# GpSimd's softmax normalisation: from a product of two tensors to a product with two scalars

## The chip, the cores and the metric

The kernel runs on 8 cores of one Trainium2 chip, one program on all of them, each core with one image of the batch and with no traffic between cores. The metric is device time in microseconds (us) of the slowest core. In a core TensorE (PE; its weight loads are PEld) multiplies matrices, VectorE (DVE), ScalarE (ACT) and GpSimd (POOL) work on tensors, and SyncE (SP) issues most of the transfers. Each engine runs its own list of instructions in the order in which it was written; semaphores are the only order between engines.

## The reference

Two blocks of attention follow each other on an image of 512 channels and 32 x 32 = 1024 pixels (8 images, one for each core). Cut to what matters:

```
layer 0:  xn  = group_norm(x, 32 groups) * gn_w + gn_b
          q, k, v = split(qkv_w @ xn + qkv_b)            # 8 heads of 64 channels
          w   = softmax(q^T k / sqrt(64), axis=-1)       # 1024 x 1024 for each head
          x   = (x + proj_w @ (w v) + proj_b) / sqrt(2)
layer 1:  the same attention without the norm, with its own weights
          x   = x + proj(softmax(q k^T / sqrt(64)) v)
```

The softmax divides each row of exponentials by the row's sum. That division is the operation that the change touches.

## The kernel before

**Units and steps.** A head's 1024 x 1024 scores are cut into 8 blocks of 128 rows. One block of one head is a *unit* `u`: 128 partitions (rows) by 1024 columns. The 8 heads are worked in 4 pairs, and a *step* is one block of rows of both heads of a pair, so two units. A layer has 32 steps and 64 units, the kernel 128 units.

**What happens to a unit.** PE computes its scores into one of three PSUM buffers (`ps_scores`, L344). DVE takes the negated maximum of each row (L571). ACT makes the exponentials into SBUF (`probs`, L454) and the sum of each row with them. DVE takes the reciprocal of the sums into one column of `row_inv` (L576). POOL multiplies the whole unit by that column, in place (L750): this is the instruction that changes. DVE transposes the unit in blocks of 32 x 32 (`turn`, L587), and after each fourth unit SP issues 16 transfers that complete the transposition (`shuffle`, L265). PE later multiplies the turned probabilities with the values (L375, called `pv` in the tables), ACT keeps the result in a rounded and a full copy (`o_hi` L479, `o_sum` L480), POOL subtracts the two (`o_lo`, L766), PE projects (L390) and DVE adds the projection to the running image (L597). The last four units of each layer are turned by PE instead (L360).

**Split numbers.** The projections work on values that are split into a rounded part and the rest of it. For each piece of the weights ACT rounds (L511) and POOL subtracts (`rest_w`, L760). The projections of the image to keys and queries stand at L312, those to values at L326.

**Order.** Two tables set the order by hand. `schedule(layer)` lists, for each step, what PE does after the scores of the next step: projections, `pv`, output projections. `WEIGHTS` says at the end of which step a piece of the weights is split. All small products of PE go through two PSUM banks in turn (`ps_small`); PE waits until the engine that reads a bank has freed it (`small_free`, taken in the helper at L284), and a projection to values also waits until both of its weight pieces are split.

In each step POOL multiplies the two units of the step, then makes `o_lo` if there is one, then splits a weight piece if the table has one for the step. DVE in a step takes the maximum of the first unit, the reciprocal of the unit before, turns the unit before that one, adds projections, takes the maximum of the second unit, the reciprocal of the first, and turns the last unit of the step before. The two waits by which DVE and POOL hold each other are these:

```
# DVE, inverse(layer, u)
nc.vector.reciprocal(row_inv[:, u % 8:u % 8 + 1], row_sum[:, u % 2:u % 2 + 1]).then_inc(inv_ready, 1)
# POOL, scale_probs(layer, u)
pool.wait_ge(inv_ready, 1).then_inc(inv_ready, -1)
# DVE, turn(layer, u)
dve.wait_ge(probs_ready, 2 * layer * STEPS + u + 1)
```

Of the kernel before, what the change touches and what calls it, by code (L numbers as in the profile page):

```python
# [7 lines left out]
ALU = mybir.AluOpType  # L8
# [3 lines left out]
P = 128  # L12
# [71 lines left out]
def build(nc, x, w, b, gn, pb, y):  # L84
    C, T = x.shape
# [8 lines left out]
    with ExitStack() as ctx:  # L94
        def sb(name, shape, dt=F32):
            return ctx.enter_context(nc.sbuf_tensor(name, shape, dt))

        def sem(name):
            return ctx.enter_context(nc.semaphore(name))
# [33 lines left out]
        row_inv = sb("row_inv", [P, 8])  # L133
# [8 lines left out]
        probs_ready = sem("probs_ready")  # L142
# [40 lines left out]
        def hi_count(layer, half, c):  # L183

            return (2 * layer + half) * KC + c + 1
# [5 lines left out]
        def first_w(n):  # L191

            return pt[0][:].rearrange("p c a h i -> p (c a h i)")[:, n * BANK:(n + 1) * BANK].rearrange("p (k m) -> p k m", k=KC)

        def w_tile(kind, pair, part):

            if kind == "v":
                return wv[:, part, :, pair % 2 * P:(pair % 2 + 1) * P]
            return wo[pair % 2][:, part] if kind == "o" else wt[kind][:, part]

        def passes(layer):

            used = [found for found in WEIGHTS if found[1] < PAIRS or layer + 1 < LAYERS]
            return [(len(WEIGHTS) * layer + n, *found) for n, found in enumerate(used)]
# [13 lines left out]
        def probs_of(layer, u):  # L218

            if u < 4 * SHUFFLED:  # L220
                return probs[u % 3][:]
            g = layer * QUARTERS + u // 4
            return blocks[g % 3][:].rearrange("p j h b i -> p (j h b i)")[:, u % 4 * T:(u % 4 + 1) * T]
# [516 lines left out]
        @block.gpsimd  # L740
        def _(pool):
            def own(instruction):

                instruction.then_inc(pool_own, 1)
                pool.wait_ge(pool_own, 1).then_inc(pool_own, -1)

            def scale_probs(layer, u):

                pool.wait_ge(inv_ready, 1).then_inc(inv_ready, -1)  # L749
                nc.gpsimd.tensor_tensor(probs_of(layer, u), probs_of(layer, u), row_inv[:, u % 8:u % 8 + 1].to_broadcast([P, T]), ALU.mult).then_inc(probs_ready, 1)  # L750

            def rest_x(layer, half, c, source):

                pool.wait_ge(x_hi, hi_count(layer, half, c))
                nc.gpsimd.tensor_tensor(xs[:, LO, c, halves[half]], source[:, c, halves[half]], xs[:, HI, c, halves[half]].bitcast(F32), ALU.subtract).then_inc(x_split[half][0], 1)

            def rest_w(kind, pair, source):

                pool.wait_ge(w_hi, 1).then_inc(w_hi, -1)
                own(nc.gpsimd.tensor_tensor(w_tile(kind, pair, LO), source, w_tile(kind, pair, HI).bitcast(F32), ALU.subtract))  # L760
                pool.sem_inc(w_ready[kind], 1)

            def rest_o(quarter):

                pool.wait_ge(o_out, 1).then_inc(o_out, -1)  # L765
                nc.gpsimd.tensor_tensor(o_lo[:, quarter % 2, :], o_sum[:, quarter % 2, :], o_hi[:, quarter % 2, :].bitcast(F32), ALU.subtract).then_inc(o_split, 1)  # L766

            def inverse_root():

                pool.wait_ge(var_ready, 1).then_inc(var_ready, -1)  # L770
                nc.gpsimd.tensor_tensor(rstd[:], rstd[:], power[:], ALU.pow).then_inc(rstd_ready, 1)

            per_group = C // GROUPS
            own(nc.gpsimd.memset(ident[:], 0.0))
            nc.gpsimd.affine_select(out=ident[:], in_=ident[:], compare_op=ALU.not_equal, fill=1.0, base=0, pattern=[[-1, P]], channel_multiplier=1)
            own(nc.gpsimd.memset(averager[:], 1.0 / per_group))
            by_group = averager[:].rearrange("p (g m) -> p g m", m=per_group)
            own(nc.gpsimd.affine_select(out=by_group, in_=by_group, compare_op=ALU.is_ge, fill=0.0, base=0,
                                        pattern=[[-per_group, P // per_group], [0, per_group]], channel_multiplier=1))
            nc.gpsimd.affine_select(out=by_group, in_=by_group, compare_op=ALU.is_ge, fill=0.0, base=per_group - 1,  # L780
                                    pattern=[[per_group, P // per_group], [0, per_group]], channel_multiplier=-1).then_inc(const_ready, 1)
            own(nc.gpsimd.memset(power[:], -0.5))
            inverse_root()
            for n, (kind, pair) in enumerate(FIRST_W[:2]):
                rest_w(kind, pair, first_w(n))
            for half in range(2):
                for c in range(KC // 2):

                    pool.wait_ge(x_ready[0], 1).then_inc(x_ready[0], -1)
                    rest_x(0, half, c, raw)  # L790
            for n, (kind, pair) in enumerate(FIRST_W[2:]):
                rest_w(kind, pair, first_w(2 + n))
            for layer in range(LAYERS):
                before = []
                for step in range(STEPS):
                    scale_probs(layer, 2 * step)
                    scale_probs(layer, 2 * step + 1)
                    for key in before:
                        if key[0] == "pv":
                            rest_o(key[2])  # L800
                    for n, kind, pair, at in passes(layer):
                        if at == step:
                            rest_w(kind, pair, stage[n % 2][:])
                            pool.sem_inc(stage_used[n % 2], 1)
                    before = steps[layer][step]
                for key in before + END_A:
                    if key[0] == "pv":
                        rest_o(key[2])
                if layer + 1 < LAYERS:
                    for c in range(KC // 2):  # L810
                        rest_x(layer + 1, 0, c, acc)
                for key in END_B:
                    rest_o(key[2])
                if layer + 1 < LAYERS:
                    for c in range(KC // 2):
                        rest_x(layer + 1, 1, c, acc)
# [38 lines left out]
```

## Time and profile before

| what | value |
|---|---|
| median of 3 runs | 502.15 us (501.71 to 503.05) |
| the profiled execution's own time | 501.81 us |
| its span on the slowest core, first to last instruction | 500.1 us (core 5) |
| spans of the 8 cores | 493.7 to 500.1 us |
| granted TensorE clock, mean of each core | 0.984 to 0.992 |
| busy: PE, DVE, POOL, ACT | 450.7, 372.7, 318.6, 252.3 us |
| the changed instruction, 128 times | 1.89 us each |

The span is 1.7 us shorter than the execution's time; what lies around it does not belong to any engine's instructions. The engines work side by side, so their busy times add up to far more than the span. An engine's idle time counts only if the engine that sets the end waits behind it.

### The profile page before, as it was taken

To read this page: it belongs to the slowest core of one execution; us is meant where nothing else is said; L and a number is where in the kernel's file an instruction comes from. 1 tells how busy PE (TensorE), PEld (TensorE's weight loads), DVE (VectorE), ACT (ScalarE), POOL (GpSimd) and SP (SyncE) were. 2 spreads that over 40 slices of the span, in tenths; PEclk is the share of its full clock that TensorE was granted. 3 is DMA by queue.
4 is the path that set the end of the run, shared out by engine and by line. 5 is a ranking of instruction groups with operands and counts; after the bars stand their busy time and mean duration, and the time that the engine had idled before them with its cause. 6 is when DMAs were issued, how large, how long until landed. Compare 5 with 4: busy or idle time off the path is not lost. (4 is left out here: it accounts for less than half of the span.)

```text
span 500.1 us, 8504 instructions; the slowest of 8 cores (493.7 to 500.1 us)
## 1 busy us (share of the span) xinstructions
PE 450.7 (90%) x2756; PEld 293.7 (59%) x2756; DVE 372.7 (75%) x496; ACT 252.3 (50%) x437; POOL 318.6 (64%) x211
## 2 busy tenths in 40 slices
PE   0389999999999999987889999999999999988995
PEld 0257767666565665544776776765556556544584
DVE  3675776888888895989465577688888888688842
ACT  1535565545545554545334656545554555444464
POOL 1444776877766884877432477787876687477641
PEclk9999999999999999989899999999999999998899
DMA  8400599999998999999700059899898787577763
GB/s 193 102 1 1 99 175 192 206 176 177 209 186 190 156 201 178 184 189 207 147 2 1 0 118 212 164 194 203 183 200 182 174 184 178 117 177 167 178 170 116
DMA packets 139691, 76.08 MB, mean 152 GB/s; under 512 B 10112, under 2 KB 134016, under 8 KB 139648
## 3 DMA queue, kind: packets, MB, share of 16 engines
q1 hardware_dynamic: 135904, 68.73, 66.1%
q10 hardware_dynamic: 3744, 6.82, 9.0%
q8 instruction: 22, 0.36, 0.3%
q14 instruction: 21, 0.17, 0.2%
HBM read 10.51 MB, written 2.10 MB: 25 GB/s over the span
## 5 line engine op out<-in xcount | busy, mean ns | idle before, releaser
L750 POOL TENSOR_TENSOR probs<-probs,row_inv 128x1024 f32<-128x1024 f32 x120 | 226.8, 1893 | 122.4 <-POOLq L749 69.9
L571 DVE TENSOR_REDUCE neg_max<-ps_scores 128x1 f32<-128x1024 f32 x128 | 155.0, 1213 | 79.1 <-DVEq L570 78.6
L454 ACT ACTIVATE probs<-ps_scores,neg_max 128x1024 f32<-128x1024 f32 x120 | 133.9, 1116 | 136.6 <-ACTq L450 136.2
L587 DVE STREAM_TRANSPOSE probs_blocks<-probs 128x1024 f32<-128x1024 f32 x120 | 147.0, 1225 | 6.9 <-POOL probs L750 6.9
L344 PE MATMUL ps_scores<-k_heads,q_heads 64*128 64x512 f32 x512 | 130.4, 628 | 14.5 <-ACT probs L454 7.5
L375 PE MATMUL ps_small<-probs_t,v_pixels 128*64 128x256 f32 x1024 | 118.8, 386 | 3.9 <-issue 3.1
L375 PEld LDWEIGHTS ps_small<-probs_t,v_pixels 128*64 128x64 f32 x1024 | 73.7, 138 | 39.8 <-issue 5.8
L344 PEld LDWEIGHTS ps_scores<-k_heads,q_heads 64*128 64x128 f32 x512 | 44.7, 187 | 65.7 <-issue 46.8
L390 PEld LDWEIGHTS ps_small<-o_hi,w_o 128*128 128x128 f32 x256 | 44.5, 193 | 41.3 <-issue 41.3
L390 PE MATMUL ps_small<-o_hi,w_o 128*128 128x256 f32 x256 | 62.8, 310 | 1.2 <-PEq L284 1.1
L312 PE MATMUL ps_small<-xs,w_k 128*128 128x512 f32 x192 | 49.9, 408 | 7.5 <-DVE xs L669 6.0
L326 PEld LDWEIGHTS ps_small<-w_v,xs 128*128 128x128 f32 x384 | 47.0, 191 | 8.8 <-issue 8.6
L597 DVE TENSOR_TENSOR acc<-ps_small,acc 128x512 f32<-128x512 f32 x64 | 42.4, 663 | 12.9 <-DVEq L595 12.7
L326 PE MATMUL ps_small<-w_v,xs 128*128 128x256 f32 x384 | 49.1, 285 | 2.1 <-PEq L284 2.1
L312 PEld LDWEIGHTS ps_small<-xs,w_k 128*128 128x128 f32 x192 | 35.9, 194 | 19.6 <-DVE xs L669 7.4
L312 PE MATMUL ps_small<-xs,w_q 128*128 128x512 f32 x192 | 46.8, 392 | 0.0
L312 PEld LDWEIGHTS ps_small<-xs,w_q 128*128 128x128 f32 x192 | 35.3, 188 | 10.0 <-issue 3.0
L390 PE MATMUL ps_small<-o_lo,w_o 128*128 128x256 f32 x128 | 36.5, 285 | 0.0
L766 POOL TENSOR_TENSOR o_lo<-o_sum,o_hi 128x256 fp32r<-128x256 f32 x32 | 23.6, 739 | 15.9 <-POOLq L765 15.9
L390 PEld LDWEIGHTS ps_small<-o_lo,w_o 128*128 128x128 f32 x128 | 24.9, 194 | 0.0
L454 ACT ACTIVATION_READ_ACCUMULATOR probs<-ps_scores,neg_max 128x1 f32 x120 | 23.1, 192 | 0.0
L479 ACT ACTIVATE o_hi<-ps_small,bias 128x256 fp32r<-128x256 f32 x32 | 15.0, 468 | 14.6 <-ACTq L477 14.6
(64 smaller groups left out, 246.6 us busy)
## 6 DMA issues: line engine op xcount, KB each, us to landing
probs_t<-probs_blocks SPq DMA_DIRECT2D x480, 128.0 KB, 3.4
w_stage<-w ACTq DMA_DIRECT2D x26, 256.0 KB, 5.4
acc<-x SPq DMA_DIRECT2D x8, 256.0 KB, 6.0
probs_t<-w SPq DMA_DIRECT2D x4, 256.0 KB, 9.2
y<-acc SPq DMA_DIRECT2D x4, 256.0 KB, 3.0
y<-acc SPq DMA_DIRECT2D x8, 128.0 KB, 1.9
w_stage<-w SPq DMA_DIRECT2D x2, 256.0 KB, 5.9
bias<-b SPq DMA_DIRECT2D x1, 12.0 KB, 7.7
```

The source lines that it names most:

```text
L312: last = nc.tensor.matmul(out[:], wt[kind][:, wl, k, :], xs[:, xl, k, halves[half]], start=n == 0, stop=n == len(terms) - 1)
L326: last = nc.tensor.matmul(out[:, i * 256:(i + 1) * 256], xs[:, xl, k, pixels], wv[:, wl, k, :], start=m == 0, stop=m == len(terms) - 1)
L344: last = nc.tensor.matmul(ps_s[(first + h) % SLOTS][:, halves[half]], qs[rows, p % 2, qb * P:(qb + 1) * P], ks[rows, p % 2, halves[half]], ...
L375: last = nc.tensor.matmul(out[h * D:(h + 1) * D, 0:256], vst[:, p, c, h * D:(h + 1) * D], pt[quarter % 2][:, c, :, h, :].rearrange("p a (b ...
L390: last = nc.tensor.matmul(out[:, i * 256:(i + 1) * 256], wo[p % 2][:, wl, 2 * part + i, :], o[:, quarter % 2, :], start=n == 0, stop=n == 2)
L454: nc.scalar.activation(probs_of(layer, u), ps_s[n % SLOTS][:], ACT.Exp, bias=neg_max[:, u % 2:u % 2 + 1], accum_out=row_sum[:, u % 2:u % 2 ...
L479: nc.scalar.activation(o_hi[:, quarter % 2, :], ps_m[n][:, 0:256], ACT.Identity, bias=bias_at(layer, p, 2))
L571: nc.vector.tensor_reduce(neg_max[:, u % 2:u % 2 + 1], ps_s[(2 * layer * STEPS + u) % SLOTS][:], AX_X, ALU.max, negate=True).then_inc(max_ ...
L587: done = nc.vector.transpose(blocks[g % 3][:, :, u % 2, u // 2 % 2, :], probs_of(layer, u).rearrange("p (j i) -> p j i", i=QUAD))
L597: add = nc.vector.tensor_tensor(at, ps_m[n][:].rearrange("p (c q) -> p c q", c=2), at, ALU.add)
L750: nc.gpsimd.tensor_tensor(probs_of(layer, u), probs_of(layer, u), row_inv[:, u % 8:u % 8 + 1].to_broadcast([P, T]), ALU.mult).then_inc(pro ...
L766: nc.gpsimd.tensor_tensor(o_lo[:, quarter % 2, :], o_sum[:, quarter % 2, :], o_hi[:, quarter % 2, :].bitcast(F32), ALU.subtract).then_inc( ...
```

## The change

POOL's multiplication gets another instruction. Before, it is a product of two tensors, where the second one is a single column of `row_inv` read again for each of the 1024 columns. After, it is an operation on one tensor with two scalars: each row is multiplied by its own scalar from `row_inv`, and then by the constant 1.0.

```
             def scale_probs(layer, u):
 
                 pool.wait_ge(inv_ready, 1).then_inc(inv_ready, -1)
-                nc.gpsimd.tensor_tensor(probs_of(layer, u), probs_of(layer, u), row_inv[:, u % 8:u % 8 + 1].to_broadcast([P, T]), ALU.mult).then_inc(probs_ready, 1)
+                nc.gpsimd.tensor_scalar(probs_of(layer, u), probs_of(layer, u), row_inv[:, u % 8:u % 8 + 1], 1.0, ALU.mult, ALU.mult).then_inc(probs_ready, 1)
```

The lists of PE, DVE and ACT stay the same, and no instruction of POOL moves. This is POOL's list early in a layer, from the steps in which the weights of the values and of the first output projection (`w_o`) are split; a row that stands for several instructions in a row ends with their number:

```order
-L750 TENSOR_TENSOR probs<-probs,row_inv 128x1024 x4
+L750 TENSOR_SCALAR probs<-probs,row_inv 128x1024 x4
 L760 TENSOR_TENSOR w_v<-w_stage,w_v 128x4x128
-L750 TENSOR_TENSOR probs<-probs,row_inv 128x1024 x2
+L750 TENSOR_SCALAR probs<-probs,row_inv 128x1024 x2
 L760 TENSOR_TENSOR w_v<-w_stage,w_v 128x4x128
-L750 TENSOR_TENSOR probs<-probs,row_inv 128x1024 x2
+L750 TENSOR_SCALAR probs<-probs,row_inv 128x1024 x2
 L760 TENSOR_TENSOR w_o<-w_stage,w_o 128x512
```

Each L750 is replaced where it stood, and the two pieces of `w_v` keep two multiplications between them.

## Rows read from the trace of the kernel before

**Rows 1.** The page's part 1: busy us, share of the span, instructions.

```profile
PE 450.7 (90%) x2756; PEld 293.7 (59%) x2756; DVE 372.7 (75%) x496; ACT 252.3 (50%) x437; POOL 318.6 (64%) x211
```

**Rows 2.** Busy time by stretch: us, then each engine's busy us.

```profile
core 5: us, PE busy (x) PEld busy (x) DVE busy (x) ACT busy (x) POOL busy (x), PEclk, DMA share, GB/s
90.17:228.25 138.08, 130.77 (x799) 79.23 (x798) 116.28 (x154) 71.79 (x129) 103.00 (x65) 0.99 1.00 185
```

**Rows 3.** The same stretch, line 750 alone.

```profile
90.17:228.25 138.08, 83.17 (x44) 0.99 1.00 185
```

**Rows 4.** PE's waits: total us, times, longest us.

```profile
PE ps_scores L344 <- ACT probs L454: 7.5, 4, 1.9
PE ps_scores L344 <- ACT q_heads L462: 3.5, 4, 0.9
PE ps_small L375 <- issue: 3.1, 1, 3.1
PE ps_small L326 <- PEq L284: 2.1, 4, 0.8
PE ps_scores L344 <- issue: 1.8, 2, 0.9
```

**Rows 5.** All waits of DVE for POOL in the attention stages.

```profile
DVE probs_blocks L587 <- POOL probs L750: 6.9, 8, 1.4
```

**Rows 6.** POOL's groups, shapes apart: count, busy us, mean ns, idle before.

```profile
L750 POOL TENSOR_TENSOR probs<-probs,row_inv 128x1024 f32<-128x1024 f32 x120 | 226.8, 1893 | 122.4 <-POOLq L749 69.9 <-POOLq L765 32.3 <-POOLq L759 20.2
L766 POOL TENSOR_TENSOR o_lo<-o_sum,o_hi 128x256 fp32r<-128x256 f32 x32 | 23.6, 739 | 15.9 <-POOLq L765 15.9
...
L760 POOL TENSOR_TENSOR w_o<-w_stage,w_o 128x512 fp32r<-128x512 f32 x8 | 10.2, 1276 | 0.0
...
L778 POOL TENSOR_SCALAR_AFFINE_SELECT averager<-averager 128x128 f32<-128x128 f32 x1 | 0.3, 349 | 0.2 <-POOLq L745 0.2
...
L775 POOL TENSOR_SCALAR_AFFINE_SELECT ident<-ident 128x128 f32<-128x128 f32 x1 | 0.3, 292 | 0.3 <-POOLq L745 0.3
L774 POOL MEMSET ident<- 128x128 f32 x1 | 0.2, 204 | 0.3 <-POOLq L849 0.3
...
L782 POOL MEMSET power<- 128x4 f32 x1 | 0.1, 101 | 0.0
```

**Rows 7.** Timeline from 69 us: start us, us, engine, line, [idle before].

```profile
69.30 0.63 ACT L511 ACTIVATE w_v<-w_stage 128x512 fp32r<-128x512 f32 x1
...
72.12 1.89 POOL L750 TENSOR_TENSOR probs<-probs,row_inv 128x1024 f32<-128x1024 f32 x1 [2.10 <-POOLq L759]
...
73.98 1.28 POOL L760 TENSOR_TENSOR w_v<-w_stage,w_v 128x512 fp32r<-128x512 f32 x1
...
75.68 3.10 PE L326 MATMUL ps_small<-w_v,xs 128*128 128x256 f32 x24 [0.31 <-PEq L284]
```

**Rows 8.** Timeline from 85.9 us, the same columns.

```profile
85.93 1.89 POOL L750 TENSOR_TENSOR probs<-probs,row_inv 128x1024 f32<-128x1024 f32 x1 [2.93 <-POOLq L765]
...
88.46 1.28 POOL L760 TENSOR_TENSOR w_k<-w_stage,w_k 128x512 fp32r<-128x512 f32 x1
...
90.17 3.74 POOL L750 TENSOR_TENSOR probs<-probs,row_inv 128x1024 f32<-128x1024 f32 x2 [0.43 <-POOLq L749]
90.56 0.15 DVE L576 RECIPROCAL row_inv<-row_sum 128x1 f32<-128x1 f32 x1
...
92.10 1.25 DVE L587 STREAM_TRANSPOSE probs_blocks<-probs 128x1024 f32<-128x1024 f32 x1 [1.38 <-POOL probs L750]
...
93.84 1.21 DVE L571 TENSOR_REDUCE neg_max<-ps_scores 128x1 f32<-128x1024 f32 x1
...
95.17 1.12 ACT L454 ACTIVATE probs<-ps_scores,neg_max 128x1024 f32<-128x1024 f32 x1 [3.19 <-ACTq L450]
...
96.33 0.28 PE L390 MATMUL ps_small<-o_hi,w_o 128*128 128x256 f32 x1
...
96.63 0.47 ACT L480 ACTIVATE o_sum<-ps_small,bias 128x256 f32<-128x256 f32 x1
...
97.36 0.83 PE L326 MATMUL ps_small<-w_v,xs 128*128 128x256 f32 x5 [0.75 <-PEq L284]
```

## The prediction

> **What bounds the kernel now.** The page's busy times come first: PE is busy for 450.7 of 500.1 us, DVE for 372.7, POOL for 318.6 [rows 1]. POOL carries the changed instruction, but it is the third engine, so its busy time alone says nothing. The table by stretches follows, over the middle of layer 0: from 90.17 to 228.25 us PE is busy for 130.77 of 138.08 us, 95%, and POOL for 103.00, 75% [rows 2]. So PE sets the pace, and a faster POOL gives back only what PE loses while it waits, at the end of some chain, for POOL. The list of PE's waits is what matters therefore, and each wait has to be followed back to see whether a multiplication of line 750 stands in it.
>
> In that list [rows 4] PE waits for exponentials four times (7.5 us). That wait runs through scores, row maximum and exponential, and PE itself started the chain; no POOL instruction stands in it. The waits for fresh queries (3.5 us, and 1.8 us put down to "issue" at the same place of a pair) run from PE through one ACT instruction and back. The one wait of 3.1 us of a `pv` is for transfers at the end of layer 0. What is left is line 326, the projection to values: 2.1 us in four waits, two in each layer. Both kinds end at POOL, though the list names only the helper that takes the bank.
>
> The first kind is in the timeline at 75.68 us, where PE idles for 0.31 us [rows 7]. This projection needs both pieces of `w_v`. ACT has rounded the second by 69.93, but POOL begins its subtraction only at 73.98, right behind the multiplication that started at 72.12, and ends it at 75.26; 0.42 us later PE goes on. The bank itself had been free for long.
>
> The second kind is at 97.36 us, where PE idles for 0.75 us [rows 8]. It waits for the bank that ACT frees with `o_sum`, at 97.10. ACT was late because the exponential at 95.17 came first, that one waited for the maximum at 93.84, and DVE was late with it because its transposition, ready to go behind the reciprocal (90.56 + 0.15), waited 1.38 us for POOL until 92.10. POOL was late because of a multiplication at 85.93, then `o_lo`, the subtraction at 88.46, and the wanted multiplication at 90.17, one behind the other. Two multiplications stand in that chain.
>
> DVE waits for POOL eight times in all, 6.9 us [rows 5]. Two of them are the one of 1.38 us and its like in layer 1. Behind the other six (4.1 us together) PE has work of its own for as long as it takes DVE and ACT to catch up, so they cost nothing. The sum bears this out: in the stretch of [rows 2] PE idles for 138.08 - 130.77 = 7.31 us. Two of the four waits for exponentials (3.75 on average by their total) and three for queries (half of 3.5 + 1.8, 2.65) fall into it, which with the 0.75 makes 7.15, so nearly all idle time is named.
>
> **The change part by part.** It removes 128 products of two tensors of 1.893 us and puts 128 operations on one tensor in their place. No other instruction, wait or transfer is added or moved. Its one unknown is X, the time of the new instruction: the trace has no such operation on POOL. Bounds come from POOL's groups [rows 6].
>
> From below: a fill reads nothing. It takes 101 ns for 4 columns and 204 ns for 128, so 0.83 ns a column. 1024 columns give 0.85 us and 0.10 us of start, X = 0.95.
>
> Near by: products of two full tensors take 739 ns for 256 columns and 1276 ns for 512, so 2.10 ns a column behind a start of 0.20 us. The present multiplication comes to (1893 - 202) / 1024 = 1.65 ns a column; its second operand is one column read over and over. The selections have one tensor as input and do several things to each column: 292 and 349 ns for 128 columns. With the same start of 0.20 us that is 0.70 to 1.15 ns a column, X = 0.92 to 1.38.
>
> From above: without any start the slower selection is 2.73 ns a column, X = 2.79. And if each of the two multiplications cost what the one costs now, X = 3.79.
>
> I take X = 1.1 us, between the fill and the selections, since both are, like the new instruction, without a second tensor. POOL's spans can be rough, but the two multiplications back to back in [rows 8] take 3.74 us together, so 1.89 is also their true spacing.
>
> The saving is then 0.79 us for each multiplication. At the first place one multiplication stands in the chain, more than 0.31, so the wait goes. At the second place two stand in it, 1.58 us, so DVE's 1.38 goes, and `o_sum` ends at 97.10 - 1.38 = 95.72; PE's work before it ends at 96.33 + 0.28 = 96.61, so 0.89 us are to spare and the 0.75 go. For this DVE must come 0.75 earlier, for which 0.38 for each multiplication are enough: the whole gain is there from X = 1.51 down, and below that X doesn't matter. What is late next is PE's wait for queries, which starts from PE's own work and moves forward with it.
>
> At the ends of the layers four multiplications stand close together, but the wait that [rows 4] has there, 3.1 us in layer 0, is for transfers, so I count nothing.
>
> The sum: four waits, 2.1 us by [rows 4]. The profiled execution took 501.81 us (span 500.1); less 2.1 that is 499.7. It lay 0.34 below the median of 502.15, so for the median 500.0 us.
>
> What POOL gains beside this, 128 x 0.79 = 101 us of its 318.6, lands in its own idle time.
>
> The Trainium skill has two rules that bear on X. GPSIMD Engine Reference, "Engine selection", says that an operation with one input runs at about line rate there, which is on the side of a short X, as the fill's row is. The same page, "Elementwise — side-by-side cycle accounting", speaks against the change: it gives about 1.8 cycles for an element as the best that a tight loop reaches, whatever its inputs. By that page's clock of 1.2 GHz, X would be an estimated 1.74 us with the rows' start, the saving 0.15, and the whole gain 2 x (0.15 + 0.30) = 0.9 us.
>
> **The rivals.**
>
> *The second tensor is not what costs.* What POOL pays for a second operand may be little: the present instruction, with a repeated column, is already at 1.65 ns against 2.10 for two full tensors. Take X halfway between 1.51 and now, 1.70: the saving is 0.19, the first place gives 0.19, the second 0.38, both layers 1.14, so 501.0 us; at X = 1.89 nothing, 502.15. For it: two multiplications are asked for, not one. Against it: the selections do as much and stay at 1.15 ns or less.
>
> *The gain of layer 0 is taken back at its end.* PE waits there 3.1 us for transfers [rows 4]. If those are held by the transfer engines rather than by the transposition that starts them, PE only waits longer, and layer 0's 1.06 us are lost: 501.1 us. For it: the transfer engines are at a share of 1.00 over the stretch [rows 2]. Against it: transfers start when DVE has transposed a fourth unit, and DVE moves forward with PE.
>
> *POOL becomes the bound.* This is the side that is slower. In the stretch of [rows 2, 3] POOL has 138.08 / 44 = 3.14 us for each multiplication, and its other work takes (103.00 - 83.17) / 44 = 0.45. From X = 2.69 on POOL has no gap left, DVE's transpositions wait, and everything behind them. At X = 2.79 that is 0.10 x 128 = 13 us, 515; at 3.79 it is 1.10 x 128 = 141 us, 643. For it: a pair of scalar operations could be done by a general loop. Against it: 2.79 supposes no start time at all, and a fill's two rows show one.
>
> **How the numbers follow.** About 0.3% (1.5 us) is what a measurement of this kernel tells from no change, since its three runs lie within 1.3 us; faster means below 500.6, slower above 503.7. The forecast (X up to 1.51 and both layers' waits given back) gets 0.56. It lies 0.6 us beyond the bound, so about four fifths of it count as faster, the rest as the same. The second tensor that costs little gets 0.17, nearly all of it the same; the gain taken back in layer 0 gets 0.14, most of it the same; POOL as the bound gets 0.10, slower; 0.03 remain for a larger gain by a luckier granted clock of the slowest core. That is 0.52 faster, 0.37 the same, 0.11 slower. The likeliest case's own range is 499.0 to 501.0: the runs before scatter by 0.4 below and 0.9 above their median. With the first two rivals the range is 499.0 to 502.7, the upper end being no gain and half a microsecond of scatter; what it leaves out is POOL as the bound and the tails.
>
> **What would show it.** The new line 750 near 1.1 us and POOL's busy time near 218 us; DVE's wait for POOL of 6.9 us at or near zero; PE's 2.1 us of waits at line 326 gone, while its waits for exponentials and queries and its busy time stay; and the later stages of each layer about 1.1 us earlier after the second place. A line 750 above 1.51 would make it wrong in size, one above 2.69 in sign. So would a wait of the `pv` at the end of layer 0 that has grown by a microsecond, with a short line 750.

## The result and the profile after

The change makes the kernel faster: **498.27 us** (median) against 502.15 before. The ratio is 0.992, with a 95% interval of 0.990 to 0.994, so 4 us less (2.9 to 5.1). A second measurement on another chip, with more runs, gave medians of 497.82 against 501.49; its ratio is 0.9935 (0.991 to 0.996), by which 3.3 us less. The forecast was 500.0 us with a range of 499.0 to 502.7; the first result lies 0.7 us below that range, and the gain is well over the 2.1 us that had been counted. In four of the runs below, all on one chip, the cores of die 0 had a lower granted clock in every execution, so of these only the spans of die 1's cores are compared.

From the page of the kernel after (slowest core, core 6), the busy times and three groups that answer to [rows 1, 5, 6] (behind the counts: busy us, mean ns of one | idle time before them):

```profile
PE 448.8 (90%) x2756; PEld 294.0 (59%) x2756; DVE 371.8 (75%) x496; ACT 252.0 (51%) x437; POOL 221.4 (45%) x211
L750 POOL TENSOR_SCALAR probs<-probs,row_inv 128x1024 f32<-128x1024 f32 x120 | 135.1, 1126 | 207.3 <-POOLq L749 108.9
L587 DVE STREAM_TRANSPOSE probs_blocks<-probs 128x1024 f32<-128x1024 f32 x120 | 146.9, 1224 | 0.0
L326 PE MATMUL ps_small<-w_v,xs 128*128 128x256 f32 x384 | 49.0, 285 | 0.0
```

X, the one unknown, came out at 1.126 us, where 1.1 was taken. POOL's busy time fell by 97 us. DVE's 6.9 us of waiting for POOL ahead of its transpositions are gone, and so is PE's idle time ahead of line 326. PE's waits on the slowest core (total us, times, longest) keep the other rows of [rows 4] as they were:

```profile
PE ps_scores L344 <- ACT probs L454: 7.4, 4, 1.8
...
PE ps_small L375 <- issue: 4.0, 2, 3.4
PE ps_scores L344 <- ACT q_heads L462: 3.5, 4, 0.9
PE ps_scores L344 <- issue: 1.8, 2, 0.9
```

Line 326 has no row any more. The wait of a `pv` (L375) for transfers at the end of layer 0 is the only one of these rows that is not steady; it differs by core in both kernels. PE's list has more rows, at the start and the ends of the layers, which [rows 4] and the prediction's "What is left is line 326" pass over. One of them, `PE ps_small L390 <- PEq L284: 1.1, 4, 0.4`, names the same helper as line 326; on core 5 it reads the same in both kernels.

The two places of the prediction, in the timeline of the kernel after on core 5, the core of [rows 7, 8]. The first place:

```profile
71.91 1.14 POOL L750 TENSOR_SCALAR probs<-probs,row_inv 128x1024 f32<-128x1024 f32 x1 [3.62 <-POOLq L759]
...
73.00 1.27 POOL L760 TENSOR_TENSOR w_v<-w_stage,w_v 128x512 fp32r<-128x512 f32 x1
73.14 1.99 PE L344 MATMUL ps_scores<-k_heads,q_heads 64*128 64x512 f32 x8
...
75.06 1.69 PE L326 MATMUL ps_small<-w_v,xs 128*128 128x256 f32 x12
```

The subtraction starts 1.09 us behind the start of the multiplication, where it was 1.86 [rows 7], and ends at 74.27, well before PE is through with the scores. The second place:

```profile
85.35 1.12 POOL L750 TENSOR_SCALAR probs<-probs,row_inv 128x1024 f32<-128x1024 f32 x1 [4.63 <-POOLq L765]
...
88.85 1.12 POOL L750 TENSOR_SCALAR probs<-probs,row_inv 128x1024 f32<-128x1024 f32 x1 [0.46 <-POOLq L749]
...
90.03 1.23 DVE L587 STREAM_TRANSPOSE probs_blocks<-probs 128x1024 f32<-128x1024 f32 x1
...
94.55 0.47 ACT L480 ACTIVATE o_sum<-ps_small,bias 128x256 f32<-128x256 f32 x1
...
95.72 0.28 PE L390 MATMUL ps_small<-o_hi,w_o 128*128 128x256 f32 x1
...
95.84 1.84 PE L326 MATMUL ps_small<-w_v,xs 128*128 128x256 f32 x14
```

The transposition follows its reciprocal without a wait (1.38 us before), and `o_sum` ends at 95.02, 0.82 us before PE takes the bank.

**Where the time came from.** The two kernels have the same 2756 matmuls of PE in the same order, so the starts of the same matmuls can be laid beside each other, here core 5 of each. What a place gives is how far the kernel after is ahead at the group of matmuls behind it, less how far it was ahead at the group in front of it. At the second place these are the rows of the kernel before, then of the kernel after:

```profile
95.64 0.39 PE L390 MATMUL ps_small<-o_hi,w_o 128*128 128x256 f32 x1
...
100.40 1.99 PE L344 MATMUL ps_scores<-k_heads,q_heads 64*128 64x512 f32 x8
```

```profile
95.04 0.39 PE L390 MATMUL ps_small<-o_hi,w_o 128*128 128x256 f32 x1
...
98.81 1.99 PE L344 MATMUL ps_scores<-k_heads,q_heads 64*128 64x512 f32 x8
```

Before, 4.76 us lie between the two starts, after 3.77, which is 0.99 less. Away from the starts and the ends of the layers there are five such places:

| place, by the time of before | us gained up to its first matmul | us gained up to the group behind | idle time listed before |
|---|---|---|---|
| 75.68, L326, layer 0 | 0.38 | 0.36 | 0.31 |
| 97.36, L326, layer 0 | 0.91 | 0.99 | 0.75 |
| 183.82, L312, layer 0 | 0.30 | 0.39 | 0.14, not listed |
| 312.06, L326, layer 1 | 0.38 | 0.36 | 0.31 |
| 333.75, L326, layer 1 | 0.92 | 0.99 | 0.76 |
| sum | 2.89 | 3.09 | 2.1 in the four listed |

The second sum is what counts, since the first matmuls behind a wait still move against their neighbours. Over the middles of the two layers (40 to 209 and 246 to 444 us of before) the kernel after gains 3.05 to 3.12 us on each of its eight cores, while the other cores of the kernel before differ from core 5 by 0.09 at most. All other steps are at the start of the kernel and at the ends of the layers; they lie at transfers' landings and at stretches of half clock, and differ by core and execution.

Two things were missed. First, each listed wait was short. In the kernel after, with nothing to wait for, L326 starts at 95.84, while the matmul ahead of it ends at 95.72 + 0.28 = 96.00 by the trace: 0.16 us *before* that end, because matmuls overlap and their ends are modelled. At the first place it is 75.13 - 75.06 = 0.07. A listed wait of 0.75 is therefore a loss of 0.75 + 0.16 = 0.91 up to the first matmul and 0.99 up to the group behind, and one of 0.31 a loss of 0.38 and 0.36. Second, a third place had the same kind of chain. The kernel before, core 5:

```profile
172.39 1.89 POOL L750 TENSOR_TENSOR probs<-probs,row_inv 128x1024 f32<-128x1024 f32 x1 [0.98 <-POOLq L765]
...
174.24 0.72 POOL L766 TENSOR_TENSOR o_lo<-o_sum,o_hi 128x256 fp32r<-128x256 f32 x1
...
174.92 1.28 POOL L760 TENSOR_TENSOR w_v<-w_stage,w_v 128x512 fp32r<-128x512 f32 x1
...
176.63 3.74 POOL L750 TENSOR_TENSOR probs<-probs,row_inv 128x1024 f32<-128x1024 f32 x2 [0.43 <-POOLq L749]
...
178.55 1.25 DVE L587 STREAM_TRANSPOSE probs_blocks<-probs 128x1024 f32<-128x1024 f32 x1 [0.78 <-POOL probs L750]
...
183.09 0.47 ACT L480 ACTIVATE o_sum<-ps_small,bias 128x256 f32<-128x256 f32 x1
...
183.40 0.28 PE L390 MATMUL ps_small<-o_hi,w_o 128*128 128x256 f32 x1
...
183.82 0.94 PE L312 MATMUL ps_small<-xs,w_k 128*128 128x512 f32 x3
```

It is the second place over again: a multiplication, `o_lo`, a weight piece (here the next layer's `w_v`, so layer 1 has no such place), the wanted multiplication, DVE late by 0.78, and with it `o_sum`, which ends at 183.56. PE's gap is 183.82 - 183.68 = 0.14 us, below what the list counts as a wait; no bracket stands behind the row. The kernel after, same core:

```profile
174.34 1.12 POOL L750 TENSOR_SCALAR probs<-probs,row_inv 128x1024 f32<-128x1024 f32 x1 [0.46 <-POOLq L749]
...
176.11 1.23 DVE L587 STREAM_TRANSPOSE probs_blocks<-probs 128x1024 f32<-128x1024 f32 x1
...
180.62 0.47 ACT L480 ACTIVATE o_sum<-ps_small,bias 128x256 f32<-128x256 f32 x1
...
181.80 0.28 PE L390 MATMUL ps_small<-o_hi,w_o 128*128 128x256 f32 x1
...
181.93 0.86 PE L312 MATMUL ps_small<-xs,w_k 128*128 128x512 f32 x3
```

Here L312 starts 182.08 - 181.93 = 0.15 before the modelled end, so the gap of 0.14 had been a loss of 0.29 to 0.30 up to this matmul, and of 0.39 up to the group behind.

### The profile page after: what moved, and what is told of

It is laid out like the page before. It is cut to its first block and busy times, and to the rows that moved or that the text cites. A ratio compares the mean times of both kernels' runs of the same rounds, so it can differ in the third digit from the quotient of the medians.

```text
span 496.5 us, 8504 instructions; the slowest of 8 cores (489.8 to 496.5 us)
## 1 busy us (share of the span) xinstructions
PE 448.8 (90%) x2756; PEld 294.0 (59%) x2756; DVE 371.8 (75%) x496; ACT 252.0 (51%) x437; POOL 221.4 (45%) x211
## 5 line engine op out<-in xcount | busy, mean ns | idle before, releaser
L750 POOL TENSOR_SCALAR probs<-probs,row_inv 128x1024 f32<-128x1024 f32 x120 | 135.1, 1126 | 207.3 <-POOLq L749 108.9
L344 PE MATMUL ps_scores<-k_heads,q_heads 64*128 64x512 f32 x512 | 128.4, 620 | 14.4 <-ACT probs L454 7.4
L375 PE MATMUL ps_small<-probs_t,v_pixels 128*64 128x256 f32 x1024 | 120.0, 389 | 4.9 <-issue 4.0
L375 PEld LDWEIGHTS ps_small<-probs_t,v_pixels 128*64 128x64 f32 x1024 | 74.8, 139 | 40.7 <-issue 7.7
L390 PEld LDWEIGHTS ps_small<-o_hi,w_o 128*128 128x128 f32 x256 | 43.8, 190 | 40.0 <-issue 40.0
L390 PE MATMUL ps_small<-o_hi,w_o 128*128 128x256 f32 x256 | 61.8, 306 | 1.2 <-PEq L284 1.2
L312 PE MATMUL ps_small<-xs,w_k 128*128 128x512 f32 x192 | 50.3, 411 | 6.8 <-DVE xs L669 6.1
L326 PEld LDWEIGHTS ps_small<-w_v,xs 128*128 128x128 f32 x384 | 47.0, 191 | 6.2 <-issue 6.1
L326 PE MATMUL ps_small<-w_v,xs 128*128 128x256 f32 x384 | 49.0, 285 | 0.0
L312 PEld LDWEIGHTS ps_small<-xs,w_k 128*128 128x128 f32 x192 | 36.3, 196 | 18.7 <-DVE xs L669 7.4
L312 PE MATMUL ps_small<-xs,w_q 128*128 128x512 f32 x192 | 46.8, 393 | 0.0
L312 PEld LDWEIGHTS ps_small<-xs,w_q 128*128 128x128 f32 x192 | 35.4, 188 | 10.1 <-issue 3.0
L390 PE MATMUL ps_small<-o_lo,w_o 128*128 128x256 f32 x128 | 36.1, 282 | 0.0
L390 PEld LDWEIGHTS ps_small<-o_lo,w_o 128*128 128x128 f32 x128 | 24.4, 190 | 0.0
```

What stands on the lines that cost most here:

```text
L312: last = nc.tensor.matmul(out[:], wt[kind][:, wl, k, :], xs[:, xl, k, halves[half]], start=n == 0, stop=n == len(terms) - 1)
L326: last = nc.tensor.matmul(out[:, i * 256:(i + 1) * 256], xs[:, xl, k, pixels], wv[:, wl, k, :], start=m == 0, stop=m == len(terms) - 1)
L344: last = nc.tensor.matmul(ps_s[(first + h) % SLOTS][:, halves[half]], qs[rows, p % 2, qb * P:(qb + 1) * P], ks[rows, p % 2, halves[half]], ...
L375: last = nc.tensor.matmul(out[h * D:(h + 1) * D, 0:256], vst[:, p, c, h * D:(h + 1) * D], pt[quarter % 2][:, c, :, h, :].rearrange("p a (b ...
L390: last = nc.tensor.matmul(out[:, i * 256:(i + 1) * 256], wo[p % 2][:, wl, 2 * part + i, :], o[:, quarter % 2, :], start=n == 0, stop=n == 2)
L750: nc.gpsimd.tensor_scalar(probs_of(layer, u), probs_of(layer, u), row_inv[:, u % 8:u % 8 + 1], 1.0, ALU.mult, ALU.mult).then_inc(probs_rea ...
```

## The experiments

The theory: all the time comes from eight of the 128 multiplications, those in the chains of these places: units 9, 13 and 14 of each layer, 41 and 42 of layer 0. Rivals: a gain spread over all of them, one at the ends of the layers, or chance in the granted clock.

**The change again, the eight alone, all but the eight.** The first run repeats the changed kernel. The second makes this choice in `scale_probs`, and the third has its two branches exchanged:

```
+                if u in (9, 13, 14) or layer == 0 and u in (41, 42):
+                    nc.gpsimd.tensor_scalar(probs_of(layer, u), probs_of(layer, u), row_inv[:, u % 8:u % 8 + 1], 1.0, ALU.mult, ALU.mult).then_inc(probs_ready, 1)
+                else:
                     nc.gpsimd.tensor_tensor(probs_of(layer, u), probs_of(layer, u), row_inv[:, u % 8:u % 8 + 1].to_broadcast([P, T]), ALU.mult).then_inc(probs_ready, 1)
```

Expected of the change again: 

> The changed kernel once more, in five rounds, for a narrower interval than the 0.990 to 0.994 of the first result. Counting theory: all that the change gives back are the waits of TensorE that end at GpSimd; by matching each matmul group of the two traces on core 5 these are 0.38, 0.91 and 0.30 us in layer 0 and 0.38 and 0.92 us in layer 1, 2.9 us in all, ratio 0.9942 (499.3 of 502.2), and what the first result shows beyond that is chance in the granted clock and in the transfers at the end of layer 0. Rival theory, the whole of GpSimd: a further microsecond or more comes from the other multiplications, since the transfers at the end of layer 0 start or land sooner; then the ratio stays at 0.992 or less.

Expected of the eight alone: 

> The new instruction for eight of the 128 multiplications only: units 9, 13, 14, 41 and 42 of layer 0 and 9, 13 and 14 of layer 1, which are the ones in the chains that end in TensorE's waits; the other 120 are products of two tensors as before. Counting theory: the same time as the changed kernel within 0.3%, ratio about 0.994, with TensorE's waits at line 326 gone though GpSimd is still busy for about 312 us and VectorE still waits for it at the other places (about 3.3 us). Rival, the whole of GpSimd: clearly less gain than the changed kernel, a ratio of 0.996 or more when that one is at 0.992. Prediction as it stood (three kinds of places were two): the units 41 and 42 would have given nothing.

Expected of all but the eight: 

> The other way round: 120 multiplications with the new instruction, and only units 9, 13, 14, 41 and 42 of layer 0 and 9, 13 and 14 of layer 1 as products of two tensors. Counting theory: GpSimd's busy time falls to about 228 us and the time does not move, ratio 0.999 to 1.001 with TensorE's waits at line 326 still near 2 us; a neighbouring multiplication in the second chain could shave a few tenths. Rival, the whole of GpSimd: at least a third of the gain is still there, ratio 0.997 or less.

Measured, mean span of the cores of die 1 and their granted clock: before 497.5 (0.987), the change 493.4 (0.988), the eight 494.9 (0.987), all but the eight 496.0 (0.990). A fit over these spans gives 3.8 us for 0.01 of clock; at one clock the change gains 3.5, the eight 2.4 and all but the eight 0.15, each to 0.7 us or so. By this fit the clock of that one run, not the 120 multiplications, stood behind its 1.4 us; the repetition on another chip tests it.

**The same three on another chip.**

Expected of the change: 

> The changed kernel on the same chip as the next two, in five rounds. Counting theory: 2.9 us for the waits, and with what the last 20 units of a layer may add (late_third: 0.4 us at equal granted clock, at the edge of its error) 2.9 to 3.4 us, ratio 0.993 to 0.994. If the first result's 4.0 us are all caused by the change, 0.992 or less again.

Expected of the eight: 

> The eight multiplications of the three chains alone, once more. Counting theory: 2.9 us, ratio 0.9935 to 0.995, within half a microsecond of the changed kernel. Rival, the whole of GpSimd: at most two thirds of the changed kernel's gain.

Expected of all but the eight: 

> The other 120 multiplications alone, once more. Counting theory: the time of the kernel before within 0.5 us, ratio 0.999 to 1.001, and a mean granted clock on undisturbed dies like that of the kernel before on this chip; the higher clock of the first time was chance. Rival, the whole of GpSimd: 1.4 us as the first time, ratio 0.997.

Measured: the change 497.82 us, ratio 0.9935 (0.991 to 0.996); the eight 499.41, 0.9952 (0.993 to 0.997); all but the eight 502.15, 1.0007 (0.999 to 1.003), before being 501.49. So 120 short multiplications give nothing that can be told from zero, and eight give most of it. Of the expectations that of the eight was missed: they were to come within half a microsecond of the change, and lie 1.6 above it; their gain is near the two thirds of the change's that the rival allowed (2.1 of 3.7 us by the medians, 2.4 of 3.3 by the ratios). The waits of all but the eight, of PE and of DVE, show why:

```profile
PE ps_small L326 <- PEq L284: 2.2, 4, 0.8
```

```profile
DVE probs_blocks L587 <- POOL probs L751: 3.6, 3, 1.4
```

PE's four waits at line 326 are those of [rows 4]; of DVE's eight waits [rows 5] the five that were not in a chain are gone, and no time came of it. The three that are left (3.6 us) are the second place of both layers and the third place.

By the spans, too, the eight gave about 1 us less than the whole change both times. Laying PE's matmuls beside those of before shows the same five gains as above and two new steps in the other direction, at the keys' projection of 109.56 and at its like in layer 1: 0.20 and 0.19 up to the first matmul, 0.30 each up to the group behind. The run with eight on the second chip, core 3:

```profile
103.12 3.75 POOL L753 TENSOR_TENSOR probs<-probs,row_inv 128x1024 f32<-128x1024 f32 x2 [0.43 <-POOLq L749]
...
105.04 1.25 DVE L587 STREAM_TRANSPOSE probs_blocks<-probs 128x1024 f32<-128x1024 f32 x1 [0.66 <-POOL probs L753]
...
109.58 0.47 ACT L480 ACTIVATE o_sum<-ps_small,bias 128x256 f32<-128x256 f32 x1
...
109.99 0.28 PE L390 MATMUL ps_small<-o_hi,w_o 128*128 128x256 f32 x1
...
110.31 1.40 PE L312 MATMUL ps_small<-xs,w_k 128*128 128x512 f32 x5
```

With PE moved forward, the next pair of long multiplications (units 17 and 18, with `o_lo` and a piece of `w_q` between them) is late in its turn, and a wait that the kernel before doesn't have takes back 0.60. This leaves 3.09 - 0.60 = 2.49.

**Twelve: units 17 and 18 of both layers too.**

```
+                if u in (9, 13, 14, 17, 18) or layer == 0 and u in (41, 42):
```

Expected: 

> The kernel before, with the new instruction for twelve of the 128 units: the eight of the run before (9, 13, 14 of each layer, 41 and 42 of layer 0) and units 17 and 18 of both layers. In the run with eight, the keys' projection (L312) behind units 17 and 18 starts 0.20 us later in layer 0 and 0.19 in layer 1 than the kernel before has it against the work ahead of it: DVE waits 0.66 us there for two products of two tensors, back to back at 103.12. Theory (the eight short instructions move PE forward by 1.3 us and uncover this next wait, which the whole change doesn't have, since its units 17 and 18 are short too): both steps go, the counted sum is 2.9 us in place of 2.9 - 0.4 = 2.5, and the time is about 2.9 us below that of the kernel before, ratio 0.994. DVE's waits for POOL fall from five (3.1 us) to three (about 1.7 us). Rival (what eight give and what the whole change gives differ by chance, or by the mass of the other 120 multiplications): the steps of 0.2 stay, and the time is 2.4 us below, ratio 0.995. The two times lie too close for the rounds alone; the steps in the trace decide.

Measured: 498.21 us against 501.23, ratio 0.9946 (0.992 to 0.997). Core 0 of it, the same places:

```profile
DVE probs_blocks L587 <- POOL probs L753: 1.8, 3, 0.8
```

```profile
108.11 0.28 PE L390 MATMUL ps_small<-o_hi,w_o 128*128 128x256 f32 x1
...
108.23 2.90 PE L312 MATMUL ps_small<-xs,w_k 128*128 128x512 f32 x12
```

Both new steps are gone, and only the five gains are left. The table lays two measures of each kernel side by side: what the matched starts of PE give over the middles of the layers, which hardly differs from core to core, and the mean span of the cores of all its runs, less that of the kernel before on the same chip (each difference uncertain by about 0.6 us; granted clocks of 0.989 to 0.990 throughout):

| kernel | gain by matched starts, eight cores of one profile | mean span | before on the same chip | less than before |
|---|---|---|---|---|
| the change | 3.03 to 3.12 | 493.47 | 496.81 | 3.3 |
| twelve | 2.97 to 3.11 | 493.57 | 496.27 | 2.7 |
| units up to 43 of each layer | 3.03 to 3.12 | 493.68 | 497.04 | 3.4 |
| eight | 2.43 to 2.53 | 494.57 | 496.81 | 2.2 |
| units from 44 on | -0.05 to 0.05 | 496.38 | 497.04 | 0.7 |
| all but the eight | -0.07 to 0.03 | 496.60 | 496.81 | 0.2 |

Twelve short multiplications move PE as far as 128 do, to 0.1 us, and the spans agree with that as far as they can tell.

**Early and late in a layer.** The choice is `u < 44` in the one kernel and `u >= 44` in the other, in both layers, to see whether something is gained at a layer's end.

Expected of the late third: 

> The new instruction only for units 44 to 63 of each layer, none of which stands in the three chains; the other 88 are products of two tensors. Counting theory: TensorE's waits at line 326 stay at about 2.1 us and the spans at equal granted clock do not move (within 0.5 us). The question left open is the granted clock: kernels with a fast GpSimd have shown 0.9895 on undisturbed dies, those with a slow one 0.9869, worth about 1 us. If that comes from the ends of the layers, where the half-speed windows lie, this kernel shows about 0.989 to 0.990 and gains about 1 us; if it is chance, about 0.987 like the kernel before on the same chip.

Expected of the first 44: 

> The new instruction for units 0 to 43 of each layer, so for all eight of the chains, and products of two tensors for the last 20 units of each layer. Counting theory: TensorE's waits at line 326 are gone and at equal granted clock the spans are shorter by 2.4 to 3.0 us than before. If the higher clock comes from the ends of the layers, the clock stays at that of the kernel before and the gain at 2.4 to 3.0 us; if it comes with a fast GpSimd in the middle, the gain is about 4 us.

Measured against 502.02: the late third 502.03, ratio 1.0002 (0.997 to 1.003); the first 44 498.33, ratio 0.9935 (0.991 to 0.996). The late third keeps the waits at line 326:

```profile
PE ps_small L326 <- PEq L284: 2.2, 4, 0.8
```

The time shows neither a gain nor a loss from the layers' ends. The mean span of the late third, 0.7 us lower than before, lies at the edge of its uncertainty. Nor does the granted clock follow POOL: it is 0.989 to 0.990 in all these kernels, which the expectation of the late third had left open.

**How short must it be.** The new instruction, cut into two, three or five pieces of the columns, makes the same product in more time. The cut into two; the two engines that count pieces wait for twice as many:

```
-                dve.wait_ge(probs_ready, 2 * layer * STEPS + u + 1)
+                dve.wait_ge(probs_ready, 2 * (2 * layer * STEPS + u + 1))
...
+                cuts = (0, 512, 1024)
+                for first, end in zip(cuts, cuts[1:]):
+                    piece = probs_of(layer, u)[:, first:end]
+                    nc.gpsimd.tensor_scalar(piece, piece, row_inv[:, u % 8:u % 8 + 1], 1.0, ALU.mult, ALU.mult).then_inc(probs_ready, 1)
```

Expected of two pieces: 

> The new instruction in two pieces of 512 columns. From the five pieces (439 ns for 205 columns) and the whole (1126 ns for 1024) a start of 0.27 us and 0.84 ns a column: 1.39 us for a unit. By the prediction's bound of 1.51 us the whole gain stays: TensorE's waits at line 326 at zero. If the bound was wrong, some wait is there.

Expected of three pieces: 

> The new instruction in three pieces, by the same two numbers 1.66 us for a unit, 0.23 less than the product of two tensors. Counting by chains: the first chain gives back 0.23 of its 0.31, the second twice 0.23 of its 0.75, so about 0.08 and 0.29 us are left in each layer, 0.7 us of TensorE's waits at line 326 in all, against 2.1 before. If instead one multiplication stood in the second chain and not two, about 1.2 us would be left.

Expected of five pieces: 

> The new instruction on five pieces of about 205 columns each, so that the same work with the same kind of instruction takes longer: with a start of 0.20 us and 0.90 ns a column 1.93 us in all for a unit, about as long as the product of two tensors (1.89), or less if starts overlap. Counting theory, where only the time counts: at 1.9 us the whole gain is lost, ratio 0.999 to 1.002, TensorE's waits at line 326 back at about 2 us; at 1.5 us or less for a unit the gain is kept. Rival, the kind of instruction: reading one tensor instead of two leaves more for the other engines, so the gain stays (ratio 0.994 or less) even with a unit at 1.9 us.

The groups of two pieces, then of three:

```profile
L753 POOL TENSOR_SCALAR probs<-probs,row_inv 128x512 f32<-128x512 f32 x240 | 163.6, 695 | 179.3 <-POOLq L749 179.3
```

```profile
L753 POOL TENSOR_SCALAR probs<-probs,row_inv 128x341 f32<-128x341 f32 x240 | 132.6, 553 | 153.0 <-POOLq L749 152.9
L753 POOL TENSOR_SCALAR probs<-probs,row_inv 128x342 f32<-128x342 f32 x120 | 66.9, 557 | 0.0
```

PE's wait at line 326 with three pieces (with two it has no row):

```profile
PE ps_small L326 <- PEq L284: 0.5, 2, 0.3
```

And of five pieces, the group and then PE's wait and DVE's, core 5:

```profile
L753 POOL TENSOR_SCALAR probs<-probs,row_inv 128x205 f32<-128x205 f32 x480 | 203.9, 439 | 102.3 <-POOLq L749 100.5
```

```profile
PE ps_small L326 <- PEq L284: 3.5, 4, 1.2
```

```profile
DVE probs_blocks L587 <- POOL probs L753: 13.4, 14, 1.8
```

A unit takes 2 x 0.695 = 1.39 us in two pieces, 1.66 in three and 2.19 in five. At 1.39 the waits are gone, and all five places give as much as with the whole change. At 1.66 the first place gives 0.26 of its 0.36, the second 0.51 of its 0.99, about twice as much since two multiplications stand in its chain, and the third all 0.39: 1.9 us in all. Of the first place a rest too small for the list remains, and of the second the listed 0.5 us in both layers together (0.7 had been expected for both places); the prediction's bound was 1.51. At 2.19, longer than the 1.89 that was aimed at (a piece costs a start of its own), waits are longer than before. In time: two pieces 498.48 and three 498.46 us, one run each, which can't tell them apart; their mean spans are 493.6 and 495.1, to about 1.5 us. Five pieces, by the spans of die 1, were 2.6 us slower than before at one clock (to 0.7 us), and by the matched starts of its cores 4 and 5 2.0 us: it undoes the change and goes on in the other direction. So it is the time of a unit and not the kind of instruction that counts.

## Why the prediction was wrong in size

The direction and the mechanism held, step by step:

- **X.** 1.1 was taken between the fill and the selections, 1.126 measured. The rival that a second tensor is not what costs is out: the same product without it takes 0.77 us less. The best case of 1.8 cycles in the Trainium skill's GPSIMD Engine Reference, "Elementwise — side-by-side cycle accounting", by which X would have been an estimated 1.74 us, differs from the measurement, which decides. The prediction's reading "whatever its inputs" passes over the sentence before it in that section, "For k ≤ 2 the body is RD/WR-port-bound at 1.03 cyc/elem", whose k is not explained there. With the clock of 1.2 GHz on that page of the Trainium skill this is an estimated 0.86 ns, and the 0.84 ns a column found below agree with it. The statement in "Engine selection" of the same page of the Trainium skill, that one input runs at about line rate, agrees too: 0.84 ns is within 0.01 of the fill's rate.
- **The two places of line 326.** Both waits went in both layers, as worked out, and nothing else took their place: the waits for exponentials and queries stayed at 7.4 and 3.5 us. The stages behind the second place come 1.35 us earlier in each layer, where 1.1 was forecast.
- **The bound of 1.51.** Two pieces (1.39) and three (1.66) lie on its two sides and do what it says. The bound itself was taken from the listed 0.75: with the 0.91 that PE's first matmul gained it would be 1.893 - 0.91 / 2 = 1.44, and no run tells the two apart.
- **The gain taken back at the end of layer 0.** Not seen. PE's idle time ahead of L375 is 0.9 to 5.4 us by core before and 0.8 to 4.9 after (mean over the cores 3.4 and 2.3, 2.3 in the second profile of the change, 3.7 in that of the twelve and 2.6 in that of all but the eight). It moves by more from core to core than between kernels.
- **POOL as the bound.** Far off, at 221.4 us busy.

**The step that failed is the sum: "four waits, 2.1 us by [rows 4]".** The five places make 3.09. The four waits were 2.70 of it, since a listed gap leaves out the 0.07 to 0.16 us by which PE's next matmul would have overlapped the modelled end of the last, and what the first matmuls behind it lose; and 0.39 were behind one of the DVE waits of which the prediction said that "behind the other six (4.1 us together) PE has work of its own", "so they cost nothing". One of the six, that of 0.78 at 178.55, did cost. The account of PE's idle time, 7.31 us with 7.15 of it named, had left 0.16, and passed over it; 0.14 of this was the third place. That the eight multiplications carry it is shown by leaving them long (nothing gained) and by shortening them alone (all five places gain in full, and 0.60 is lost at a new one).

With 3.1 in place of 2.1 the forecast would have been 499.1, just inside the range. The first result lies another 0.8 us below that, within its own interval (2.9 to 5.1 less); the ratios of the later measurements give 3.3, 2.7 for the twelve and 3.3 for the first 44, on both sides of 3.1. The range reached down by the runs' scatter alone, and so had no room for a term that was mis-sized by 1.0. What the first result shows beyond 3.1 is not told apart from chance: half clock and landings at the ends of the layers differ by more than that between cores of one execution.

## What to carry to other kernels

An engine off the critical path repays a faster instruction only in the few chains that end in a wait of the engine that sets the pace: 12 of 128 instructions moved PE as far as all of them here. Follow every wait of the engine between (here each of DVE's eight) down to the pacing engine's next start, and don't stop at its list of waits: a gap too small for the list can be a real loss (0.14 us of gap cost 0.39), and a listed gap behind a matmul can be short of the loss (0.75 cost 0.99). Where two kernels run the same list on the pacing engine, the starts of the same groups show what each place gives to about 0.02 us, while the time scatters by several tenths. Shortening only the instructions that stand in the chains uncovers the next one, so ask after each gain what is late next.

## What the runs showed of the hardware

**The price of the new form on POOL.** 439 ns for 205 columns, 553 for 341, 695 for 512 and 1126 for 1024 lie on a line: 0.84 ns a column behind a start of 0.27 us. That is the fill's rate [rows 6], so by these rows reading a column and multiplying it twice add nothing to writing it. The product with a column read over and over had 1.65 ns a column, if its start is the 0.20 us of the products of two full tensors.

**Half clock behind pauses.** Behind some of PE's pauses, most of them at a layer's end, the granted clock is 0.50, that is 1.2 GHz, in place of 1.00. The kernel after, core 6, by stretches in the columns of [rows 2]:

```profile
205.00:209.30 4.30, 4.30 (x33) 2.04 (x29) 3.40 (x5) 2.54 (x6) 3.03 (x3) 1.00 1.01 205
209.30:212.70 3.40, 1.55 (x12) 1.11 (x12) 3.22 (x5) 1.21 (x2) 1.73 (x2) 1.00 0.99 141
212.70:216.00 3.30, 3.30 (x11) 1.30 (x8) 2.66 (x4) 1.73 (x3) 1.20 (x2) 0.50 0.83 133
```

Ahead of the fall PE was busy for 1.55 of 3.40 us; then it worked through the next stretch at half clock. How often this happens differs between the cores of one execution of one kernel, before and after alike. The mean clocks of 0.986 to 0.996 in the profile after mean about 4 to 14 us at half clock (twice the missing share of spans of 490 to 496 us), so two cores with the same instructions differ by several microseconds (489.8 to 496.5). This, with the landings, is the scatter against which a change of 3 us is measured.
